# A two-layer decoder on one core: attention cores with maxima per quad of heads on GpSimd, three score buffers, division inside the core, turned output

## The edit

1. The stacks lie in DRAM as (part, feature, head, token), with the parts of k in reverse, so that three transfers load the q stack of a half and three the k stack, instead of six each. The weights' columns are put in the order of features first, by four ScalarE copies ahead of each projection. The first sequence is loaded in quarters.
2. The scores have three PSUM banks instead of two; the bank that held turned sums and maxima is gone. The units run 32 ahead of the steps.
3. The maxima are handled for each quad: GpSimd splits them into three bf16 parts with four small instructions, TensorE turns the parts by four bf16 matmuls into a score bank, ScalarE copies them once, and one transfer puts them into the stack. VectorE does nothing for them beyond the maxima.
4. A quad's sums stay turned. Their denominators go by a small transfer to another tile, VectorE inverts them, one transfer writes the reciprocals to DRAM, one spreads them over 32 partitions each, and GpSimd multiplies. These steps are spaced over later quads (`due`). The quads are stored turned, and the output stages load them so: eight transposes and two ScalarE copies for each sequence are gone there.
5. The slots of the experts are cleared in the second core instead of in the first output stage. The norms in the first projection use 64 rows instead of 128.

```diff
+AHEAD = 32
+RING_BANKS = 3
+QUNITS = UNITS // QUADS
+TURN_AFTER = 20
+TURN_EARLY = (AHEAD - TURN_AFTER + 4) // 4
...
                         for made in (s_hi, s_mid, s_lo):
                             sp.wait_ge(made[par], it * 4 + j + 1)
-                        sp.dma_start(k.split[ds(b, 1), s, :, m * P:(m + 1) * P, :].rearrange("b c p t -> p (b c) t"),
+                        sp.dma_start(k.split[ds(b, 1), s, :, m * (HD // 2):(m + 1) * (HD // 2), :, :].rearrange("b c e h t -> (e h) (b c) t"),
                                      parts[par][:, s, m, :, :]).then_inc(s_st[par], 16)
...
+        def load_q(eng, b, par, h0, h1, done):
+            for r, n in REPS:
+                src = k.split[ds(b, 1), 0, 0:n, :, h0:h1, :].rearrange("b c e h t -> (b c e) (h t)")
+                eng.dma_start(qs[par][r * HD:(r + n) * HD, h0:h1, :].rearrange("e h t -> e (h t)"), src).then_inc(done, 16)
+
+        def load_k(eng, b, par, h0, h1, done):
+            for r, n in REPS:
+                src = k.split[ds(b, 1), 1, 3 - n:3, :, h0:h1, :].rearrange("b c e h t -> (b c e) (h t)")
+                eng.dma_start(ks[par][r * HD:(r + n) * HD, h0:h1, :].rearrange("e h t -> e (h t)"), src).then_inc(done, 16)
...
+        def due(nth, par, p, usual, at_end, since):
+
+            back = [usual]
+            if isinstance(nth, int):
+                i = (nth - B + 2) * QUADS + p - since
+                near = lambda i: max(at_end, usual - max(0, i + 1))
+                back = [n for n in range(near(i - 1), near(i) - 1, -1) if 0 <= nth * QUADS + p - n < B * QUADS]
+            return [(nth + (p - n) // QUADS, (par + (p - n) // QUADS) % 2, (p - n) % QUADS) for n in back]
...
+                def move_sums(nb, pb, q):
+
+                    if not before_it(nb, q):
+                        wait_apart(ph, sp, s_inv, nb * QUADS + q - 1)
+                    wait_apart(ph, sp, s_out, nb * QUADS + q + 1)
+                    sp.dma_start(total[q % 2][:, :], turned[pb][q][HD::VW, :]).then_inc(s_total[q % 2], 16)
+
+                def keep_recips(nb, pb, q):
+
+                    wait_apart(ph, sp, s_inv, nb * QUADS + q + 1)
+                    sp.dma_start(k.recips[ds(nb, 1), q].rearrange("b j t -> (b j) t"), inverse[q % 2][:, :]).then_inc(s_kept[q % 2], 16)
+
+                def spread_recips(nb, pb, q):
+
+                    if not before_it(nb, q):
+                        wait_apart(ph, sp, s_norm, nb * QUADS + q - 1)
+                    wait_apart(ph, sp, s_kept[q % 2], nb * 32 + q // 2 * 16 + 16)
+                    sp.dma_start(over[q % 2][:, :], k.recips[ds(nb, 1), q].rearrange("b (j a) t -> (b j) a t", a=1).broadcast_to((4, VW, N))
+                                 ).then_inc(s_over[q % 2], 16)
+
+                def store(nb, pb, q):
+
+                    wait_apart(ph, sp, s_norm, nb * QUADS + q + 1)
+                    sp.dma_start(k.attn[ds(nb, 1), q].rearrange("b p t -> p (b t)"), turned[pb][q][:, :]).then_inc(s_store[pb][q], 16)
+
+                def quads(nth, par, p):
+
+                    for quad in due(nth, par, p, 6, 3, 5):
+                        store(*quad)
+                    for quad in due(nth, par, p, 3, 2, 2):
+                        keep_recips(*quad)
+                    for quad in due(nth, par, p, 1, 1, 0):
+                        move_sums(*quad)
+                    for quad in due(nth, par, p, 4, 2, 3):
+                        spread_recips(*quad)
+
+                def batch(it, par, nth, left=2):
...
+                        quads(nth, par, p)
+                        if p == 2 and left == 2:
+                            sp.wait_ge(s_t[1], nth * STEPS + STEPS // 2)
+                            load_half(0, nth + 2, par)
+                    if left == 2:
+                        sp.wait_ge(s_t[1], nth * STEPS + STEPS)
+                        load_half(1, nth + 2, par)
 
                         wait_apart(ph, sp, s_pv[1], nth * (STEPS // 2) + STEPS // 2)
                         load_values(nth + 2, par)
...
+                def parts(q, nth, par, first=False):
+
+                    done = nth * QUADS + q
+                    rm, pt = rowmax[par][:, :, 4 * q:4 * q + 4], maxpart[q % 2]
+                    if not (first and q < 2):
+                        pool.wait_ge(s_mt, done - 1)
+                    wait_apart(ph, pool, s_max, nth * UNITS + (q + 1) * QUNITS)
+                    nc.gpsimd.tensor_copy(pt[:, :, 0:4], rm).then_inc(s_part, 1)
+                    pool.wait_ge(s_part, done * 4 + 1)
+                    nc.gpsimd.tensor_tensor(maxrest[:, :, :], rm, pt[:, :, 0:4], ALU.subtract).then_inc(s_part, 1)
+                    wait_apart(ph, pool, s_part, done * 4 + 2)
+                    nc.gpsimd.tensor_copy(pt[:, :, 4:8], maxrest[:, :, :]).then_inc(s_part, 1)
+                    pool.wait_ge(s_part, done * 4 + 3)
+                    nc.gpsimd.tensor_tensor(pt[:, :, 8:12], maxrest[:, :, :], pt[:, :, 4:8], ALU.subtract).then_inc(s_part, 1)
+
+                def normalise(nb, pb, q):
+
+                    wait_apart(ph, pool, s_over[q % 2], nb * 32 + q // 2 * 16 + 16)
+                    nc.gpsimd.tensor_tensor(turned[pb][q][:, :], turned[pb][q][:, :], over[q % 2][:, :], ALU.mult).then_inc(s_norm, 1)
+
+                def batch(it, par, nth, first=False, left=2):
+
+                    for p in range(QUADS):
+                        if p < QUADS - 1:
+                            parts(p + 1, nth, par, first)
+                        elif left:
+                            parts(0, nth + 1, 1 - par)
+                        if mask is not None and p == 0 and left and not first:
+
+                            pit, ppar = prior(it, par)
+                            pool.wait_ge(s_t[1], nth * STEPS)
+                            one_mask(pit + 1, ppar)
+                        if mask is not None and p == 2 and left == 2:
+                            pool.wait_ge(s_max, (nth + 1) * UNITS)
+                            add_mask(it + 1, par)
+                        for quad in due(nth, par, p, 5, 2, 4):
+                            normalise(*quad)
...
+                def scores(u, nth, par, first=False):
...
                     h, i, n = unit(u)
...
-                    pe.wait_ge(s_max[u % 2], nth * (UNITS // 2) + u // 2)
...
-                                     start=True, stop=True).then_inc(s_s[u % 2], 1)
-
...
+                def turn(q, nth, first=False, last=False):
+
+                    slot = turn_slot(q)
+                    pe.wait_ge(s_part, (nth * QUADS + q) * 4 + 4)
+                    if last and q == QUADS - 1:
+                        pe.wait_ge(s_max, nth * UNITS + UNITS)
+                    else:
+                        wait_slot(slot, nth + (q == QUADS - 1), first and q < QUADS - 1)
                     for i in range(TB):
-                        last = nc.tensor.transpose(m_bank[0:H // 2, i * P:(i + 1) * P], rowmax[par][:, i, half * 8:half * 8 + 8], k.ident[:, :])
+                        last = nc.tensor.matmul(s_bank[slot % RING_BANKS][0:12, i * P:(i + 1) * P], maxpart[q % 2][:, i, :], ident16[:, :],
+                                                start=True, stop=True)
                     last.then_inc(s_mt, 1)
...
-                        if s % (STEPS // 2) == 0:
-                            pe.wait_ge(s_mrow[s // (STEPS // 2)][par], it * 48 + 48)
+                        if s % TB == 0:
+                            q = s // TB
+                            pe.wait_ge(s_mrow[q % 2], nth * 32 + q // 2 * 16 + 16)
                         units = units_of(s, nth, par, last)
...
+                        scores_t(s, 0, nth, par)
+                        for v in units[0:2]:
+                            scores(*v, first=first and v[2] == par)
+                        scores_t(s, 1, nth, par)
+                        for v in units[2:3]:
+                            scores(*v, first=first and v[2] == par)
                         if s:
                             sum_values(s - 1, nth, par)
                         elif not first:
                             sum_values(STEPS - 1, nth - 1, 1 - par)
...
+                        for v in units[3:4]:
+                            scores(*v, first=first and v[2] == par)
+                        if (s + TURN_EARLY) % TB == 0:
+                            q = (s + TURN_EARLY) // TB % QUADS
+                            if q:
+                                turn(q, nth, first, last)
+                            elif not last:
+                                turn(0, nth + 1)
...
+                def copy_max(q, nth, first=False):
+
+                    act.wait_ge(s_mt, nth * QUADS + q + 1)
+                    if not (first and q < 2):
+                        act.wait_ge(s_mrow[q % 2], nth * 32 + q // 2 * 16)
+                    nc.scalar.activation(maxrow[q % 2][:, :], s_bank[turn_slot(q) % RING_BANKS][0:12, :], ACT.Copy).then_inc(s_mc, 1)
+
+                def send_max(q, nth, par):
+
```

(104 more changed lines are left out.)

497 lines of the change are left out of this document (203 added, 294 removed).

## The computation

```python
x = x + L0_attn(layernorm(x))          # silu on q, k, v; scores from directions, norms and scales; causal
x = x + L0_xattn(layernorm(x), ctx)    # q from x, k and v from ctx; masked keys
x = x + L0_ffn(layernorm(x))           # eight experts, the best one for each token
x = x + L1_attn(layernorm(x))          # retention, then a feed-forward part
x = x + L1_xattn(layernorm(x), ctx)    # as L0_xattn, without a mask
x = x + L1_ffn(layernorm(x))           # a linear layer with quantised rows and weights
...
scores = einsum('bhqd,bhkd->bhqk', q, k) / sqrt(16)
attn = softmax(scores, axis=-1)
out = einsum('bhqk,bhkd->bhqd', attn, v)          # then (b, q, h*16) @ Wo + bo
```

## Where the time went without the edit

| | us |
|---|---|
| median of three runs | 2857.45 |
| the profiled execution | 2856.29 |
| its span | 2854.5 |
| TensorE busy | 2372.0 (83%) |
| VectorE busy | 1596.0 (56%) |
| ScalarE busy | 1288.2 (45%) |
| GpSimd busy | 641.1 (22%) |

### One profiled run, no edit

How to read it: one execution, slowest core, us unless ns; L and a number is a source line. 1 busy time by engine, 2 the same in 40 slices (tenths; PEclk the granted TensorE clock), 3 DMA queues, 4 the chain that set the end, 5 groups by cost and what they waited for, 6 DMA issues and landing times. The chain is left out here.

```text
span 2854.5 us, 43894 instructions
## 1 busy us (share of the span) xinstructions
PE 2372.0 (83%) x12790; PEld 1253.3 (44%) x12839; DVE 1596.0 (56%) x4403; ACT 1288.2 (45%) x1996; POOL 641.1 (22%) x509
## 2 busy tenths in 40 slices
PE   6948989979389999997719998589969589999965
PEld 3413444456223333333619997356646222222233
DVE  6756767535377776771600000446635478878657
ACT  4714556626326665564103332123316347767721
POOL 4530101003421111211340000454433300000022
PEclk9968999989669999998859999699989779999977
DMA  3475766256945544521655554200005865555122
GB/s 132 159 151 80 120 107 95 54 171 207 203 70 84 89 75 75 80 41 49 212 168 191 177 179 145 66 23 0 0 28 194 203 84 86 101 84 87 34 69 66
DMA packets 254898, 302.46 MB, mean 106 GB/s; under 512 B 19600, under 2 KB 217744, under 8 KB 254608
## 3 DMA queue, kind: packets, MB, share of 16 engines
q1 hardware_dynamic: 211488, 223.33, 36.4%
q10 hardware_dynamic: 40176, 68.82, 8.3%
q0 software_dynamic: 3072, 8.39, 0.9%
HBM read 200.86 MB, written 98.44 MB: 105 GB/s over the span
## 5 line engine op out<-in xcount | busy, mean ns | idle before, releaser
L909 ACT ACTIVATE core_probs<-core_t 128x1024 f32<-128x1024 f32 (+3 forms) x768 | 680.6, 912 | 429.7 <-PE core_t L832 187.0
L785 PE MATMUL core_s<-core_ks,core_qs 96*128 96x512 bf16 (+3 forms) x1536 | 531.5, 383 | 180.3 <-DMA core_ks<-qk_split 87.1
L829 PE MATMUL core_t<-core_qs,core_ks 99*128 99x512 bf16 (+3 forms) x1536 | 479.8, 359 | 12.9 <-ACT core_probs L909 7.4
L986 DVE CUSTOM_DVE_ANT_0 core_scratch<-core_s,core_add_q 128x512 f32<-128x512 f32 x512 | 342.6, 690 | 168.3 <-PE core_s L785 134.5
L785 PEld LDWEIGHTS core_s<-core_ks,core_qs 96*128 96x128 bf16 x1536 | 128.3, 98 | 671.4 <-DVE core_rowmax L989 223.2
L989 DVE TENSOR_REDUCE core_rowmax<-core_s 128x1 f32<-128x512 f32 x512 | 334.7, 688 | 84.3 <-PE core_s L785 80.2
L816 PE MATMUL core_o<-core_probs,core_vs 128*32 128x512 f32 (+3 forms) x3072 | 371.5, 556 | 0.7 <-ACT core_probs L909 0.7
L986 DVE CUSTOM_DVE_ANT_0 core_scratch<-core_s,core_ahead_q 128x128 f32<-128x128 f32 (+3 forms) x512 | 235.0, 489 | 115.1 <-PE core_s L785 105.2
L747 POOL TENSOR_TENSOR core_negrest<-core_negmax,core_negpart 8x512 f32<-8x512 f32 x48 | 55.2, 1150 | 1047.8 <-ACT core_negpart L926 1047.8
L829 PEld LDWEIGHTS core_t<-core_qs,core_ks 99*128 99x128 bf16 x1536 | 150.0, 99 | 145.1 <-ACT core_probs L909 40.5
L1568 DVE TENSOR_TENSOR moe_y<-moe_bank,moe_b 128x256 f32<-128x256 f32 x39 | 16.6, 425 | 323.7 <-PE moe_bank L1509 323.7
(11 more groups left out here) (230 smaller groups left out, 3342.2 us busy)
## 6 DMA issues: line engine op xcount, KB each, us to landing
moe_w1t<-in_moe_w ACTq DMA_DIRECT2D x39, 1024.0 KB, 4.9
qk_split<-proj_parts SPq DMA_DIRECT2D x96, 384.0 KB, 2.7
core_qs<-qk_split SPq DMA_DIRECT2D x288, 128.0 KB, 4.7
core_ks<-qk_split SPq DMA_DIRECT2D x252, 128.0 KB, 7.6
v_heads<-proj_v SPq DMA_DIRECT2D x24, 1024.0 KB, 5.0
core_vs<-v_heads SPq DMA_DIRECT2D x24, 1024.0 KB, 10.9
attn_out<-core_attn SPq DMA_DIRECT2D x24, 512.0 KB, 3.4
proj_cx<-in_ctx ACTq DMA_DIRECT2D x16, 512.0 KB, 4.5
```

The costliest lines, as they stand in the source:

```text
L785: nc.tensor.matmul(s_bank[u % 2][:, 0:n], qs[par][0:SROWS, h, i * P:(i + 1) * P], ks[par][0:SROWS, h, 0:n], start=True, stop=True).then_in ...
L829: last = nc.tensor.matmul(out, ks[par][0:MROWS, h, kt * P:(kt + 1) * P], qs[par][0:MROWS, h, c0:N], start=True, stop=not masked)
L909: nc.scalar.activation(probs[s % 2][:, 2 * pair:2 * pair + 2, c0:N], t_bank[pair][:, :, c0:N], ACT.Exp, scale=scale).then_inc(s_exp[pair], 1)
L986: nc.vector.tensor_tensor_reduce(out=scratch[u % 2][:, 0:n], in0=s_bank[u % 2][:, 0:n], in1=add, scale=1.0, scalar=-3.0e38, op0=ALU.add, o ...
```

## Measured

New time over old: 0.9884, so faster.

| | before | changed |
|---|---|---|
| median, us | 2857.5 (2856.78 to 2857.91) | 2825.16 (2820.06 to 2826.22) |
| ratio | 1 | 0.9884 [0.9869, 0.990] |
| profiled execution, us | 2856.29 | 2826.22 |

The account below looks back on a forecast made before the run. TensorE alone bounds the second core; in the first and third, two score banks make TensorE and VectorE wait in turn. Savings 40 + 13 + 50 + 50 + 15 - 30 give 138 us, so 2719, taken as 2725 us, range 2650 to 2805.

Parts of the forecast that it names:

- The shorter steps of the three cores: First, second and third core: a third score bank and less VectorE and TensorE work save 40, 13 and 50 us.
- The ends of the cores and the projections: Three small transfers and a GpSimd multiplication at each core's end, weight copies and strided transfers before each projection: cost 30 us.
- The output stages: Output stages after the cores: they lose transposes and copies, saving 15 us.
- the starts: Three core starts: waiting for a quarter, not a half, and 20 to 24 fewer units first save 50 us.
- The first core's 40 us: First core: the third bank lets scores run ahead, as in the third core, saving an estimated 40 us.
- The rival: Turns of maxima: TensorE waits for four GpSimd instructions, 144 us over 96 quads, ending about 2865 us; chance of slower 0.07.

## Looking back

### Why the prediction was wrong in size

**The main cause.** The kernel gained 32 us where 132 were forecast, mainly since two terms of the sum failed. The shorter steps of the three cores, put at 103 us, gave 32: without holes (stretches in which TensorE stands idle) they were worth 65, and 33 of these were lost in holes, which the forecast put at nothing. The ends of the cores and the projections, put at a cost of 30 us, took 71. The output stages lost 9 us instead of gaining 15, and only the starts gained more than forecast, 79.5 us instead of 50. The holes and the ends are shown by repairing them: with the columns' two transfers moved behind the weights, the loops written out, the loads spread and the last two quads divided without transfers, the kernel took 2720.51 us, 105 less. That this is near the 2725 forecast is chance, since the steps are still worth less than forecast and the starts more.

**The steps were forecast to give 103 us (40, 13 and 50 in the three cores) and gave 32.** The mechanism was right: with two score banks instead of three in the changed kernel, VectorE waited 0.63 us for scores in each step again, and the kernel took 2922.62 us, 97 more. (The 97 us are not the gain over the kernel before, where the maxima were turned in a bank of their own.) Two things were missed.

- The size was read from one pair of steps (a step is four heads on 128 keys). In the third core that pair takes 2.84 us, as forecast (2.85). But in every fourth step TensorE also turns a quad's maxima into a score bank. By the trace these are the steps that are longer, in all three cores: 3.2 to 3.7 us in the third, where the others take 2.8 to 2.9. The mean of an undisturbed sequence's 16 steps is 2.98. The forecast counted the new turns in the second core alone; they lengthen a sequence by about 2 us in each. Whether it is the turn's time on TensorE or the bank it takes was not tried. The first core's 40 us had been carried over from the third by analogy; its mean step fell from 2.73 to 2.50 us, or 29 us over 128 steps. Of the eight sequences of a core the first gained 5.3, 4.0 and 3.9 us, the six in the middle, holes taken out, 3.6, 1.2 and 4.6 us each, and the last lost 1.0, 3.0 and 0.6, because units that once ran far ahead now lie in it: 65 us in all by these sums, not 103.
- Holes took 33 us of the 65. Some 21 or 22 came at and behind the fourth step in the first core: TensorE waited for the small transfer of a quad's maxima while 2.5 MB of stacks and values, issued in one block, were on their way. When the same loads were spread over the sequence, these holes were gone, and the kernel took 2779.5 us instead of 2825.16. Spread with the values asked for too late, it took 2849.45: then the hole stood where the values were used. The other 11 or 12 us are the jump back of the loops over the sequences, whose excess over ordinary steps rose from 16.0 to 27.7 us over the three cores. With the loops written out the changed kernel took 2797.81 us, and the kernel before, done so, 2837.34.

**The starts were forecast at 50 us, half of what they save being given back later, and saved 79.5.** The change loads a quarter of a sequence first and makes fewer units ahead; no run tells the two apart. What is given back lies in the steps' term (the longer last sequences, 4.6 us), and is much less than half.

**The ends of the cores and the projections were forecast to cost 30 us together, and cost 71.** Here the forecast named the right causes and had their size wrong. The ends of the three cores became longer by 18.5, 13.6 and 16.9 us. Three transfers and a GpSimd multiplication follow each other behind the last quad, and the spread and the store of the quad before stand in front of them in the queue. A spread of the reciprocals alone takes 5.1 to 5.2 us. With another order of the queue the kernel took 2811.71 us; with the sums of the last two quads spread by one TensorE product each and inverted by VectorE (3.36 us, and 0.69 for the multiplication), 2786.47. In the first projection not the four weight copies were dear, but two transfers of 2 KB that turn the biases' columns in DRAM: they held the queue 13.19 us ahead of the weights, and TensorE began 15.7 us later. Issued behind the weights, they cost nothing at the start, and the kernel took 2801.45 us. The weight copies and strided stores may be the 6 us by which the first projection itself is longer; that was not tried.

**The output stages were forecast to gain 15 us and lost 9.** The transposes are gone, but the first output stage takes 39.5 us instead of 33.4. In the trace TensorE waits 7.2 us there for the turned quads to be loaded. No run tried it, and the kernel of 2720.51 us still has it (38.8 us).

**The rival did not occur.** It had each turn of maxima wait for four dependent GpSimd instructions at 1.15 us, the price of another tile (8x512), so that the kernel would get slower. On the new tile (128x16) they take 0.20 to 0.22 us each, about 1.2 us for a quad, and TensorE waited for them 3.5 us in the whole kernel. Work that is spread over 128 partitions was not to be priced by a row on 8. (A late GpSimd can still hold TensorE: with the second part of the loads put off behind a later transfer of maxima, GpSimd waited up to 12.2 us for a spread, and TensorE 20.5 us for the parts in the first core.)

### What to carry to other kernels

Price a chain of transfers at the end of a stage by its hops, one after another, and ask for each hop what stands ahead of it in the queue: spacing hides hops only while later work exists, and the last items need a way without transfers. When a change makes a small transfer urgent, look at what bulk transfers are issued just before it, and spread those in pieces over the stage, early enough for their own use. Take a step's length as the mean over a whole period of the loop, not from its best pair of steps, and look at what the other steps hold. Look for the loops' jumps, which appear as idle time with nothing waited for.

### What the runs showed of the hardware

- A loop's jump back costs time at the engine that jumps, and more when data is being loaded. The excess was 5.3 us a jump in the kernel before (16.0 over three), 9.2 in the changed kernel with 2.5 MB of loads issued just ahead of it, and 2.5 with these loads issued later; written out, it was gone. The Trainium skill says, on the page "Runtime: NRT & Kernel Launch", section "Instruction fetch mechanics", that a taken branch whose target is not held makes the engine fetch it by DMA before it goes on. The traces agree, in that VectorE stood 6.58 us there and waited for no semaphore, and that a DMA queue called "instruction" moved 0.02 MB between 2478 and 2492 us. That the fetch waits behind the loads is inferred from the three sizes, not shown.
- The time that an issue holds its queue is not that of the transfer alone. Right behind 4 MB of loads, the issue of a 256 KB weight took 7.66 us in the kernel before, and that of the next weight 0.71. The two turned transfers of 2 KB held the queue 13.19 us in that place and 4.41 us later. The Trainium skill, page "Perfetto Trace Analysis", section "What "DMA-bound" means", reads solid slices on the issuing engine as descriptor generation; since the same issue took 13.19 or 4.41 us, part of such a slice seems to be waiting behind transfers already issued.
- Spreading 8 KB of reciprocals over 128 partitions by a transfer (256 KB written) took 5.1 to 5.5 us from issue to use at the end of a core, where the DMA engines were busy for 0.12 to 0.26 of the time. By the trace one such spread goes as 128 packets of 2 KB, four at a time (it reads four rows), from 2689.76 to 2692.94 us, though the core has 16 DMA engines; a spread over more of them was not tried. The whole spread takes about as long as TensorE's product, VectorE's reciprocal and its multiplication together (5.9 us with the copy before them). VectorE's reciprocal of 128x512 took 3.36 us, its multiplication of the same size 0.69.
- A hole of some 6 us lowered TensorE's clock: the same product took 0.39 us ahead of it and 0.61 behind it. The granted clock was 1.00 (2.4 GHz) in the 4 us ahead, 0.50 (1.2 GHz) in the 3 us behind, and 0.69 on average over the 7 us after those, so the products behind the hole were slow too.
